# A mixture-of-experts loop on one core: hidden units in skewed order, one GELU over 768 columns per unit

## What was changed

TensorE's order becomes down(0) of the pair before, up(0), down(1) of the pair before, up(1): a unit's down product comes one down and one up product after its own up product. The loop of an arm gets one more turn, with conditions for its first and last turns. The two hidden blocks of a pair now lie in 768 adjacent PSUM columns each, so each GELU and each subtraction is one instruction over 768 columns. ScalarE and VectorE make their weight splits in the same unit-by-unit order. Of the next expert's rows, tile 0 is turned ahead of the second last down product, tiles 1 to 3 between the last two, and tile 4 behind the last.

```diff
-ROW_BANKS = (5, 6, 7, 6, 7)
+ROW_BANKS = (5, 6, 7, 5, 6)
...
+        h_banks = psum[:, 5:8, :].rearrange("p a n -> p (a n)")
+        def h_filling(u):
+            return h_banks[:, (u % 2) * ROW:(u % 2 + 1) * ROW]
...
 (ScalarE)
             def gelus(e, u):
-                bias = b1_cur[:, u:u + 1]
-                for part in range(2):
-                    act.wait_ge(h_filled, e * UNITS + 2 * u + part + 1)
-                    if u == 0 and part == 1:
-                        act.wait_ge(xg_split, e * ST + ST)
-                    act.activation(h_f[:, u % 2, H_COLS[part]], h_part(u, part), ACT.Gelu, bias=bias)
-                    act.activation(h_h[:, u % 2, H_COLS[part]], h_part(u, part), ACT.Gelu, bias=bias)\
-                        .then_inc(h_gelu, 1)
+                act.wait_ge(h_filled, e * FU + u + 1)
+                if u == 0:
+                    act.wait_ge(xg_split, e * ST + ST)
+                act.activation(h_f[:, u % 2, :], h_filling(u), ACT.Gelu, bias=b1_cur[:, u:u + 1])
+                act.activation(h_h[:, u % 2, :], h_filling(u), ACT.Gelu, bias=b1_cur[:, u:u + 1]).then_inc(h_gelu, 1)
...
-                for u in range(0, FU, UPL):
+                for u in range(UPL):
                     gelus(e, u)
-                    gelus(e, u + 1)
-                    if u == FU - UPL:
-                        for i in range(EARLY):
-                            rows_hi(e + 1, i)
                     w1_high(u + UPL, e)
-                    w1_high(u + UPL + 1, e)
-                    w2_high(u + UPL, e)
-                    if u == FU - UPL:
-                        for i in range(EARLY, ST):
-                            rows_hi(e + 1, i)
-                    w2_high(u + UPL + 1, e)
+                for u in range(UPL, FU):
+                    w2_high(u, e)
+                    gelus(e, u)
+                    if u == FU - 1:
+                        rows_hi(e + 1, 0)
+                    w1_high(u + UPL, e)
+                w2_high(FU, e)
+                for i in range(1, ST - 1):
+                    rows_hi(e + 1, i)
+                w2_high(FU + 1, e)
+                rows_hi(e + 1, ST - 1)
...
 (TensorE)
             def expert(e, n):
-                first, last = e * UNITS, (e + 1) * UNITS - 2 * UPL
-                with pe.Fori(e * UNITS, (e + 1) * UNITS, 2 * UPL) as at:
-                    for k in range(UPL):
-                        up(e, at, k, n)
-                    with pe.If(at == first):
+                first, last = e * FU, (e + 1) * FU
+                with pe.Fori(e * FU, (e + 1) * FU + UPL, UPL) as at:
+                    with pe.If(at == last):
+                        pe.wait_ge(h_gelu, at + 1)
+                        turn_row(e + 1, 0)
+                    with pe.If(at == first + UPL):
                         down(at, 0, True, n)
-                    with pe.Else():
+                    with pe.If(at > first + UPL):
                         down(at, 0, False, n)
                     with pe.If(at == last):
-                        for i in range(EARLY):
-                            if i == 1:
-                                pe.wait_ge(h_split, at + 2 * UPL)
+                        pe.wait_ge(h_gelu, at + UPL)
+                        for i in range(1, 3):
                             turn_row(e + 1, i)
-                    down(at, 1, False, n)
+                        pe.wait_ge(xg_split, (e + 1) * ST + 1)
+                        turn_row(e + 1, 3)
+                    with pe.Else():
+                        up(e, at, 0, n)
+                    with pe.If(at > first):
+                        down(at, 1, False, n)
+                    with pe.If(at == last):
+                        pe.wait_ge(xg_split, (e + 1) * ST + 2)
+                        turn_row(e + 1, 4)
+                    with pe.Else():
+                        up(e, at, 1, n)
...
-                turn_late_rows(e + 1)
...
 (VectorE)
             def hidden_lo(e, u):
-                for part in range(2):
-                    dve.wait_ge(h_gelu, e * UNITS + 2 * u + part + 1)
-                    dve.tensor_tensor(h_l[:, u % 2, H_COLS[part]], h_f[:, u % 2, H_COLS[part]],
-                                      f32(h_h[:, u % 2, H_COLS[part]]), ALU.subtract).then_inc(h_split, 1)
+                dve.wait_ge(h_gelu, e * FU + (UPL + u + 1))
+                dve.tensor_tensor(h_l[:, u % 2, :], h_f[:, u % 2, :], f32(h_h[:, u % 2, :]),
+                                  ALU.subtract).then_inc(h_split, 1)
```

More of the change, by code:

```diff
@@ L61 @@
 NARROW, WIDE = 512, 256
+ROW = NARROW + WIDE
 HALF = 3 * P
-ROW_BANKS = (5, 6, 7, 6, 7)
-EARLY = 3
-UNITS = 2 * FU
+ROW_BANKS = (5, 6, 7, 5, 6)
 SLOTS = [
@@ L296, in build @@
             xT_l = sb("xT_l", [P, DC, CAP], F32R)
-            h_f = sb("h_f", [P, UPL, NARROW + WIDE])
-            h_h = sb("h_h", [P, UPL, NARROW + WIDE], F32R)
-            h_l = sb("h_l", [P, UPL, NARROW + WIDE], F32R)
+            h_f = sb("h_f", [P, UPL, ROW])
+            h_h = sb("h_h", [P, UPL, ROW], F32R)
+            h_l = sb("h_l", [P, UPL, ROW], F32R)
             y_sb = sb("y_sb", [P, ST, D])
@@ L382, in first_wait, with main_start, rest_start, tiles_of @@
                 eng.wait_ge(s, value)
[L384 to L392, removed]
+        h_banks = psum[:, 5:8, :].rearrange("p a n -> p (a n)")
+        def h_filling(u):
+            return h_banks[:, (u % 2) * ROW:(u % 2 + 1) * ROW]
+        def main_start(u):
+            return 0 if u % 2 == 0 else WIDE
+        def rest_start(u):
+            return NARROW if u % 2 == 0 else 0
+        def tiles_of(n, u):
             if n * STEP > NARROW:
-                starts = [i * P if i < HALF // P else NARROW + i * P - HALF for i in range(ST)]
+                starts = [main_start(u) + i * P if i < HALF // P else rest_start(u) + i * P - HALF for i in range(ST)]
                 return [(i, P, start, 1) for i, start in enumerate(starts)]
             tiles = -(-n * STEP // P)
-            return [(i, min(P, n * STEP - i * P), i * P, 1 if i < tiles - 1 else 1 + ST - tiles)
+            return [(i, min(P, n * STEP - i * P), main_start(u) + i * P, 1 if i < tiles - 1 else 1 + ST - tiles)
                     for i in range(tiles)]
@@ L479, in load_weights @@
                 if turn is not None:
-                    sp.wait_ge(w1_split, 2 * turn)
-                    sp.wait_ge(w2_split, 2 * turn)
+                    sp.wait_ge(w1_split, turn + UPL)
+                    sp.wait_ge(w2_split, turn + UPL)
                 src = bass.ds(e * PAIRS + pair, 1)
@@ L728, in gelus @@
             def gelus(e, u):
-                bias = b1_cur[:, u:u + 1]
-                for part in range(2):
-                    act.wait_ge(h_filled, e * UNITS + 2 * u + part + 1)
-                    if u == 0 and part == 1:
-                        act.wait_ge(xg_split, e * ST + ST)
-                    act.activation(h_f[:, u % 2, H_COLS[part]], h_part(u, part), ACT.Gelu, bias=bias)
-                    act.activation(h_h[:, u % 2, H_COLS[part]], h_part(u, part), ACT.Gelu, bias=bias)\
-                        .then_inc(h_gelu, 1)
+                act.wait_ge(h_filled, e * FU + u + 1)
[3 more added lines that the diff above has]
+                act.activation(h_h[:, u % 2, :], h_filling(u), ACT.Gelu, bias=b1_cur[:, u:u + 1]).then_inc(h_gelu, 1)
+            act.sem_inc(h_gelu, UPL)
             for u in range(UPL):
@@ L931, in turn_row, with columns @@
                 ins.then_inc(xg_turned, 1)
[L933 to L936, removed]
             def up(e, at, k, n):
-                def columns(dst, cols):
-                    return product(dst[:, 0:cols.stop - cols.start],
+                def columns(start, cols):
+                    return product(h_filling(k)[:, start:start + cols.stop - cols.start],
                                    [(w1_h[:, k, c, :], w1_l[:, k, c, :], xT_h[:, c, cols], xT_l[:, c, cols])
@@ L945, in up @@
                 cols = n * STEP
-                pe.wait_ge(w1_split, at + (2 * k + 2))
-                pe.wait_ge(xg_split, e * ST + (ST if k else min(-(-cols // P), EARLY if cols > NARROW else ST)))
+                pe.wait_ge(w1_split, at + (UPL + k + 1))
+                if k == 0:
+                    pe.wait_ge(xg_split, e * ST + ST - 1)
                 if cols <= NARROW:
-                    columns(h_part(k, 0), slice(0, cols)).then_inc(h_filled, 2)
+                    columns(main_start(k), slice(0, cols)).then_inc(h_filled, 1)
                 else:
-                    columns(h_part(k, 0), slice(0, HALF)).then_inc(h_filled, 1)
+                    columns(main_start(k), slice(0, HALF))
                     if k == 0:
                         pe.wait_ge(xg_split, e * ST + ST)
+                        pe.wait_ge(h_gelu, at + UPL)
                     else:
-                        pe.wait_ge(h_gelu, at + 2)
-                    columns(h_part(k, 1), slice(HALF, CAP)).then_inc(h_filled, 1)
+                        pe.wait_ge(h_gelu, at + (UPL + 1))
```

(55 more changed lines are left out.)

## The program it belongs to

```python
h = jax.nn.gelu(jnp.einsum('ecd,edf->ecf', packed, w1) + b1[:, None, :], approximate=False)
expert_out = jnp.einsum('ecf,efd->ecd', h, w2) + b2[:, None, :]
# packed: 16 experts x 640 rows x 512; w1: 16 x 512 x 2048; w2: 16 x 2048 x 512
```

## The kernel as it stood

| | |
|---|---|
| time, median of 3 | 2126.99 us |
| profiled execution: its own time | 2137.59 us |
| profiled execution: span | 2135.9 us |
| mean granted clock of TensorE | 0.95 |
| busy: TensorE matmul / weight load | 1925.6 us (90%) / 1611.3 us (75%) |
| busy: VectorE / ScalarE / GpSimd | 1177.4 us (55%) / 1177.7 us (55%) / 598.2 us (28%) |
| TensorE matmul busy from 836 to 2136 us | 1235.84 of 1300 us |

### Its profile

How to read it: one execution, slowest core, us unless ns; L and a number is a source line. 1 busy time by engine, 2 the same in 40 slices (tenths; PEclk the granted TensorE clock), 3 DMA queues, 4 the chain that set the end, 5 groups by cost and what they waited for, 6 DMA issues and landing times.

```text
span 2135.9 us, 32812 instructions
## 1 busy us (share of the span) xinstructions
PE 1925.6 (90%) x9908; PEld 1611.3 (75%) x9909; DVE 1177.4 (55%) x2536; ACT 1177.7 (55%) x2842; POOL 598.2 (28%) x429
## 2 busy tenths in 40 slices
PE   5789888898729999999999999999999999998994
PEld 3666666766527888988988898788887878897894
DVE  5577778776644545356345436645545454437532
ACT  2666556555306655466457546756656555547642
POOL 0233434343431314033113404314033140404403
PEclk8899889898858999999999999999999999999997
DMA  5021112201133434244325424545253443425411
GB/s 212 20 80 44 46 69 79 79 29 41 65 139 118 122 129 128 83 123 142 118 80 172 126 83 135 154 134 146 88 155 111 133 118 113 128 83 172 138 53 25
DMA packets 83987, 224.98 MB, mean 105 GB/s; under 512 B 12578, under 2 KB 13218, under 8 KB 83955
## 3 DMA queue, kind: packets, MB, share of 16 engines
q1 hardware_dynamic: 63042, 181.18, 23.7%
q0 software_dynamic: 20912, 43.42, 10.8%
HBM read 184.04 MB, written 40.52 MB: 105 GB/s over the span
## 4 chain that ended last, share of the span: by engine, by line
PE 74%; DVE 12%; issue 6%; ACT 5%; POOL 1%; DMA 1%; DVEq 0%; ACTq 0%; POOLq 0%; SPq 0%
PE banks L767 13%; PE banks L769 12%; PE banks L768 12%; PE banks L970 11%; PE banks L971 10%; PE banks L972 10%; ACT prob L639 3%; DVE nmax L1112 3%; PE banks L829 2%; PE banks L865 2%; ACT h_h L735 1%; DVE h_l L1389 1%; DVE nbias L1121 1%; PE banks L841 1%; PE banks L929 1%
## 5 line engine op out<-in xcount | busy, mean ns | idle before, releaser
L1389 DVE TENSOR_TENSOR h_l<-h_f,h_h 128x512 fp32r<-128x512 f32 (+1 forms) x512 | 296.6, 582 | 454.1 <-ACT h_h L735 448.4
L767 PE MATMUL banks<-xT_h,w_h 128*128 128x384 f32 (+4 forms) x1344 | 445.5, 331 | 24.0 <-issue 12.2
L734 ACT ACTIVATE h_f<-banks,b_cur 128x512 f32<-128x512 f32 (+1 forms) x512 | 299.8, 585 | 294.8 <-PE banks L769 294.1
L769 PE MATMUL banks<-xT_h,w_l 128*128 128x384 f32 (+4 forms) x1344 | 443.4, 330 | 0.0
L768 PE MATMUL banks<-xT_l,w_h 128*128 128x384 f32 (+4 forms) x1344 | 443.1, 330 | 0.0
L596 POOL TENSOR_SCALAR y_w<-y_sb,tab_cur 128x512 f32<-128x512 f32 x80 | 173.5, 2169 | 900.1 <-DVE y_sb L1394 900.1
L970 PE MATMUL banks<-w_h,h_h 128*128 128x512 f32 (+1 forms) x1008 | 401.5, 398 | 18.1 <-DVE h_l L1389 17.9
L971 PE MATMUL banks<-w_l,h_h 128*128 128x512 f32 (+1 forms) x1008 | 394.1, 391 | 0.0
L972 PE MATMUL banks<-w_h,h_l 128*128 128x512 f32 (+1 forms) x1008 | 393.4, 390 | 0.0
L1373 DVE TENSOR_TENSOR w_l<-raw_w,w_h 128x512 fp32r<-128x512 f32 x258 | 183.4, 712 | 232.1 <-ACT w_h L720 232.0
L720 ACT ACTIVATE w_h<-raw_w 128x512 fp32r<-128x512 f32 x258 | 165.0, 640 | 263.5 <-PE banks L972 263.5
(11 more groups left out here) (150 smaller groups left out, 2435.2 us busy)
## 6 DMA issues: line engine op xcount, KB each, us to landing
raw_w<-in_w SPq DMA_DIRECT2D x258, 512.0 KB, 4.1
out_rows<-x SPq DMA_DIRECT2D x37, 256.0 KB, 2.0
x_sb<-in_x SPq DMA_DIRECT2D x8, 1024.0 KB, 6.0
xr<-in_x SPq DMA_DIRECT2D x8, 1024.0 KB, 8.3
xn_rows<-xn SPq DMA_DIRECT2D x32, 256.0 KB, 2.1
b_sb<-in_b SPq DMA_DIRECT2D x16, 256.0 KB, 4.4
xg<-xn_rows,tab_next POOLq DMA_INDIRECT x85, 4.4
xn_rows<-x SPq DMA_DIRECT2D x5, 256.0 KB
```

The source lines that it names most:

```text
L734: act.activation(h_f[:, u % 2, H_COLS[part]], h_part(u, part), ACT.Gelu, bias=bias)
L767: pe.matmul(dst, ah, bh, start=(i == 0), stop=False)
L769: ins = pe.matmul(dst, al, bh, start=False, stop=(i == n - 1))
L1389: dve.tensor_tensor(h_l[:, u % 2, H_COLS[part]], h_f[:, u % 2, H_COLS[part]], f32(h_h[:, u % 2, H_COLS[part]]), ALU.subtract).then_inc(h_s ...
```

## Expected

TensorE was taken to set the pace in the expert phase. Gains of 14, about 4 and about 3 us made 21 us less, with 2 us added for branches: 2127 - 21 + 2 = 2108 us, range 2096 to 2130.

## On the chip

The edit cost 2.3% of the run time.

The changed kernel takes 2178.86 us (median of 4 runs, 2173.9 to 2187.64) against 2130.15 us of the kernel before in the same comparison: ratio 1.0229, 95% interval 1.0185 to 1.0273. It is 49 us slower.

The account below looks back on a forecast made before the run.

Parts of the forecast that it names:

- 2 us for new branches: Expert phase: added to the forecast time for the loop's new branches; the trace before showed no gap across a branch.
- The strongest way to the other side: Pair loop: six conditions instead of two cost 0.3 us in some 140 turns, 42 us, about 2148 us; slower 0.16.
- gives nothing: Start of an expert: no down product is there to fill in, so no gain was counted.
- The clock was taken as fixed: TensorE's matmuls and their clock were to stay as they were, so the change could win little.
- 14 us of waits: TensorE's waits for `h_l` ahead of down products: of 17.9 us about 4 stay, so 14 go.
- 4 us hidden under modelled ends: Each of 37 `h_l` waits also hides up to 0.16 us under the last matmul's modelled end, about 4 us.
- The GELU over 768 columns: ScalarE, each unit: one piece costs about 0.90 us, against 0.69 + 0.48 us in two pieces.
- those waits to experts with 256 rows: The 17.9 us of `h_l` waits were thought to belong there, where TensorE is busy least and ScalarE most.
- 3 of the 9.8 us: Seams between experts: rows turned earlier, so about 3 of 9.8 us of waits ahead of up products go.

## Looking back

### Why the prediction was wrong

**The main cause.** The change added two delays to the start of every expert and took less away elsewhere. One is a chain of branches on TensorE's sequencer at a point where TensorE has nothing queued; the other is a 1.283 us load of the GELU table that slipped behind a wait. In the distances between matmul starts, the stops between the last turned row and the first up product grew by 26.7 us, the waits at an expert's first down product or in its second up product by 26.5 us, and the rest, most of it lower clock, by 12.1 us; 16.5 us were gained inside the experts. With the first turn of the loop taken out, so that an expert's entry meets no conditional and no loop head, the changed kernel took 29 us less (2150.18 us). With two waits of ScalarE swapped, so that the load can start ahead of the up product's end, it took 24 us less (2154.51 us). With both it took 2126.62 us, 52 us less, and equal to the kernel before (ratio 0.9981, 95% interval 0.9957 to 1.0006).

**The price of branches: wrong place, not only wrong size.** The prediction had 2 us for new branches, since the trace showed no gap where TensorE passed one between products. That reading was right inside an expert: four more conditionals in each of 128 turns of the loop before changed the time by a ratio of 1.0006 (0.9984 to 1.0028). It was not right between experts, and the trace of the kernel before already had a row for it: 12.2 us of "issue" (time in which the engine waited for nothing that the profile names) ahead of up products, 4.5 us of it ahead of the very first expert. The prediction listed waits from 836 us on, where that row was 6.7 us, and left it out; two of the 16 experts lie ahead of 836 us. Between experts the sequencer leaves the last arm, closes the expert loop, loads the next row count and goes through the arms again, 0.27 us a branch, with an empty queue. The change moved the last turned row into the arm, so that the branches out of the arm come behind its wait and no longer under the last down product, and put a loop head and four conditionals ahead of the first up product: 118 branches in the 15 passages instead of 45, 46.5 us of stops instead of 20.2. Of the 26.3 us more, 8.0 are in the first passage, where two branches took 3.0 and 3.2 us; the other 18.3 us go with 67 more branches, 0.27 us each on average. Four conditionals put at the entry of every expert in the kernel before, and nothing else, cost 17 us. They lengthened by 1.0 to 1.2 us only six of the 15 passages, and hardly at all the five where TensorE waited for a turned row in any case.

The Trainium skill, in "Advanced Engine Details and Errata", section "Control Flow Timing", has about 108 ns for a compare-and-branch. The records here show 0.07 us for one that falls through and 0.20 to 0.21 us for one that jumps, 0.27 us from start to start; the measurement decides.

**The strongest way to the other side was named with the wrong mechanism.** It was 0.3 us for the conditionals of each of some 140 turns, 42 us, near the 49 measured. Agreement in size was luck: four small conditionals more in every turn of the kernel before left its time as it was (2134.74 against 2133.72 us), and the true costs are paid once an expert.

**The start of an expert: "gives nothing" was a loss.** The prediction said that an expert's start, where no down product can fill in, gives nothing. It lost. Before, the first GELU had one wait ahead of it, for the filled block, and it sat on the GELU itself; the load of the GELU table ran while the engine waited (0.3 us idle ahead of 16 loads). The change put a second wait, for the turned rows, between that one and the GELU. Now the first of the two, for the filled block, stands alone ahead of the load, and it is the one that is met last: 101.6 us idle ahead of 16 loads, and a 320-row expert's first down product waited 3.05 instead of 1.04 us. Swapping the waits brought it to 1.32 us. The Trainium skill gives about 1283 ns for a load in "ScalarE: Activation LUTs", section "What ACT_TABLE_LOAD costs"; the trace agrees, with 1283 ns for each of the 16. What stays of the start's loss has two parts in the trace of the kernel with both repairs, at an expert with 320 rows: the GELU starts 3.08 us after the first up matmul instead of 2.76, as the load still waits for the turned rows, and from the GELU's start to the first down matmul it takes 2.8 us instead of 2.2. The second I put down to one GELU and one subtraction over 768 columns instead of two pieces each; no run separates that.

**The clock was taken as fixed.** The granted clock was 1.00 from 836 to 2100 us in the kernel before, and the prediction let it stay. In the changed kernel, around and behind the longer stops it was at the lower level, 1.2 instead of 2.4 GHz, for 54.4 us of the phase in eleven stretches (3.4 us in one before), which gave most of a further 12 us. In a passage where TensorE stood for 4.32 us, the next twelve matmuls over 384 columns started about 0.32 us apart instead of 0.17; after a stop of 1.74 us in the kernel before, the clock stayed at 1.00. A delay is thus dearer than its length. How much of the clock's loss belongs to which delay was not separated: with both repaired 34.0 us at the lower level stayed, and a kernel that differs from the one before by four small conditionals had 10.2 us.

**The gain inside the experts came, at nearly the predicted size.** The prediction had 14 us of waits and 4 us hidden under modelled ends. In the records of starts, the steps from up to down product other than an expert's first were 18.3 us beyond the pace and are 1.8 us now, 16.5 us less. (An expert's first such step, and the wait in its second up product, went from 5.2 to 31.7 us instead.) The GELU over 768 columns, forecast at about 0.90 us, took 0.90. One step of its argument was off: I gave those waits to experts with 256 rows, but there is one such expert; 24 of the steps, an expert's first included, with 14.7 of their 23.4 us, lay in the three with 320 rows, and behind an expert's first they vanished there.

**The passages between experts: forecast 3 us less, measured 27 us more.** The prediction took 3 of the 9.8 us of waits for turned rows as gained. Rows were turned earlier as described, and those waits did fall (11.4 to 6.9 us in the expert phase). But in most passages TensorE then waited for its own sequencer, so readiness of the rows no longer counted.

**What ate the gain even with both delays cut.** The kernel with both repairs has 73.2 us beyond the pace (what the distances between matmul starts have over undisturbed ones), the one before 71.5. Against 17.5 us gained at the later steps from up to down (18.3 to 0.8) stand 7.5 us in the passages, of which 6.6 us are in one, the first; 8.5 us at the first such step of an expert (5.2 to 13.7); 3 us in the rest. In the changed kernel's first passage two branches took 3.0 and 3.2 us, with one 16,384-byte instruction packet landing in each. In the kernel before, a branch that took 3.05 us came ahead of that passage's last turned row, where it held TensorE for 1.2 us, and no branch of the stop itself took over 0.22 us.

### What to carry to other kernels

A branch is free only while its engine has queued work; count the branches between the last instruction of one stage and the first of the next, and keep waits that block the sequencer, loop heads and first-turn conditionals out of that stretch. When a second wait is put ahead of an activation, put the one that is met last on the activation itself, so that a table load is not held behind it. Read "issue" rows of the trace as a cost of their own, and price a new stop with the lower clock behind it.

### What the runs showed of the hardware that I had not expected

- A longer TensorE program costs time even where it is never run. With 366 more instructions, nearly all jumped over, the kernel took 2388.65 us, 256 us more, with "issue" stops of up to 24.0 us and 138 instruction packets of 16,384 bytes instead of 14. With 48 more instructions and the same conditionals the time did not change. The Trainium skill, in "Advanced Engine Details and Errata", section "ISA Cache", gives lines of 16 KB for 256 instructions and 128 KB for TensorE; the packet size here agrees. Where between 48 and 366 more instructions this sets in was not measured; the changed kernel has 146 more (40 of them matmuls) and fetched 15 packets.
- A branch during which such a packet lands took 2.9 to 3.5 us instead of 0.2, two or three times in the expert phase of each kernel but the long one. In that one 78 branches took 1.3 to 6.6 us.
- Four more branches once an expert came to 17 us in all, nearly half of it (8 us) beyond the stops themselves, beside 27.2 us at the lower clock instead of 3.4.
